# Routing inside attention: gate logits, the first part's row scatter and unequal parts in a mixture-of-experts stage

## The edit

The gate logits move into attention: in each sequence, TensorE also turns the normalized rows of the sequence two before and multiplies them with the gate's weights, ScalarE copies the turned rows, and VectorE adds the bias. The parts become 40 and 24 tiles (48 and 32 with padding). The first part's routing steps are spread over VectorE's steps in sequences 22 to 24, its 40 scatters over sequences 25 to 31 on GpSimd. The rows in DRAM are zeroed from attention's SyncE, and the experts' weights are loaded at its end, into memory that it shares with two of attention's tiles. In the experts' stage the second part's routing is spread over the first 21 tiles, expert numbers are loaded into registers eight at a time, and the loops are unrolled. From tile 56 on the first part's sums stand between the tiles on VectorE, in slices of 4 tiles where they were of 8; ScalarE normalizes the first part.

The diff, cut to its core:

```diff
+PART_T = (40, 24)
...
+    def scatter(self, nc, pool, x1_all, h, tiles):
+
+        for t in tiles:
+            nc.gpsimd.indirect_dma_start(out=self.rows_dram[h], out_offset=bass.IndirectOffsetOnAxis(ap=self.slot_i[:, t:t + 1], axis=0),
+                                         in_=x1_all[:, t, :], in_offset=None).then_inc(self.scattered[h], 16)
...
 # attention, SyncE
+                    if 2 <= b < 2 + SLOT_TILES // RG:
+                        zero_rows(b - 2)
+                    if last:
+                        load_experts()
 # attention, GpSimd
+                SCATTER_FROM = PART_SEQS[0] + 5
+                A_BODY = -(-PART_T[0] // (B - SCATTER_FROM))
...
+                    scatter(b, range(A_BODY // 2))
                     if not last:
                         blocks(b + 1, 1 - par)
                         rel_blocks(b + 1, 1 - par)
+                    scatter(b, range(A_BODY // 2, A_BODY))
 # attention, ScalarE
+                def turned_x1(s, place):
+                    act.wait_ge(routing.x1T_ps, s + 1)
+                    after(act, routing.logit_ps, s - 1)
+                    nc.scalar.copy(routing.xT[:, s % 2], ps_m[:, place, :]).then_inc(routing.x1T_sb, 1)
...
+                            if u == 4 and hh == 0 and b >= 2:
+                                turned_x1(b - 2, 1)
 # attention, VectorE
+                ROUTED = {(2, 3): (0, 1), (2, 4): (2, 3), (2, 6): (4,), (2, 7): (5, 6), (3, 5): (7,), (3, 6): (8, 9), (3, 7): (10, 11, 12),
+                          (4, 2): (13, 14), (4, 3): (15,), (4, 4): (16,), (4, 5): (17, 18), (4, 6): (19,), (4, 7): (20, 21)}
...
+                        if u == 5 and b >= 2:
+                            logit(b - 2, 1)
+                        routing.steps(nc, dve, 0, ROUTED.get((b - PART_SEQS[0], u), ()), ps_m[:, 1, 2 * E * TPB:2 * E * TPB + 2 * E])
 # attention, TensorE
+                def turn_x1(s, place):
+                    pe.wait_ge(x1_ok, s + 1)
...
+                    for t in range(TPB):
+                        last = nc.tensor.transpose(ps_m[:, place, t * P:(t + 1) * P], x1_all[:, s * TPB + t], ident[:])
+                    last.then_inc(routing.x1T_ps, 1)
+
+                def logit(s, place):
...
+                    pe.wait_ge(routing.x1T_sb, s + 1)
+                    for t in range(TPB):
+                        last = nc.tensor.matmul(ps_m[:, place, t * E:(t + 1) * E], routing.xT[:, s % 2, t * P:(t + 1) * P], routing.wg_sb[:],
+                                                start=True, stop=True)
+                    last.then_inc(routing.logit_ps, 1)
...
+                        if u == 3 and b >= 2:
+                            turn_x1(b - 2, 1)
+                        if u == 4 and b >= 2:
+                            logit(b - 2, 1)
 # experts, GpSimd
+                pool.wait_ge(routing.route, ROUTE_OPS + SLOTTED)
+                routing.scatter(nc, pool, x1_all, 1, range(FIRST_T[1], NT))
...
+                pool.wait_ge(y_out, 16 * GROUPS_0)
+                for q in range(EARLY):
                     gather(q)
+                    if q >= 4:
+                        inverse_deviation(q - 4)
...
+                pool.wait_ge(y_out, 16 * GROUPS)
+                for q in range(EARLY, SLICES):
+                    gather(q)
+                    inverse_deviation(q - 2)
 # experts, VectorE
+                    if i % (2 * RG) == 0:
+                        load_experts(i // (2 * RG))
...
+                FIRST_SUM = PART_TILES[0] + 8
+                for i in range(SLOT_TILES):
+                    turned_rows(i)
+                    if i + 1 < SLOT_TILES:
+                        weights(i + 1)
+                    if i >= 2:
+                        outputs(i - 2)
+                    routing.steps(nc, dve, 1, ROUTED.get(i, ()), ps_counts)
...
+                    if i >= FIRST_SUM:
+                        q, k = (i - FIRST_SUM) // 3, (i - FIRST_SUM) % 3
+                        sums(q, ((0,), (1,), (2, 3))[k])
+                        if k == 0 and q >= 3:
+                            shifts(q - 3)
```

More of the change, by code:

```diff
@@ L59, in relative_row, with attention @@
     return min(max(r, 0), 2 * MAX_SEQ - 2)
-def attention(nc, x, wq, bq, wk, bk, wv, bv, wo, bo, rel_tab, x1_all):
+def attention(nc, x, wq, bq, wk, bk, wv, bv, wo, bo, rel_tab, x1_all, routing, arena, w_gate, b_gate, packed_w):
     sem = nc.alloc_semaphore
@@ L238, in normalize, with scatter @@
                                             ALU.mult).then_inc(x1_ok, 1)
+                SCATTER_FROM = PART_SEQS[0] + 5
+                A_BODY = -(-PART_T[0] // (B - SCATTER_FROM))
+                def scatter(b, some):
+                    if b < SCATTER_FROM:
+                        return
+                    if b == SCATTER_FROM and some[0] == 0:
+                        pool.wait_ge(routing.rows_zeroed, 16 * (SLOT_TILES // RG))
+                        pool.wait_ge(routing.route, SLOTTED)
+                        pool.wait_ge(x1_ok, PART_SEQS[0])
+                    first_tile = (b - SCATTER_FROM) * A_BODY
+                    routing.scatter(nc, pool, x1_all, 0, [first_tile + k for k in some if first_tile + k < PART_T[0]])
                 def body(b, par, first, last):
@@ L243, in body @@
                         rel_blocks(0, 0)
+                        routing.constants(nc, pool)
                     else:
@@ L451, in values @@
                     pe.wait_ge(k_sb, b + 1)
+                    after(pe, routing.logit_sb, b - 2)
+                    if b - 1 == PART_SEQS[0] + 3:
+                        pe.wait_ge(routing.route, COUNTS_IN)
                     for t in range(TPB):
@@ L570, in body, with experts @@
                             context(b, par, r)
+                        turn_x1(b - 1, 1)
                         norm(b)
+                        logit(b - 1, 1)
                         output(b)
+                        turn_x1(b, 0)
+                        logit(b, 0)
                 batches(pe, body)
-E, M = 8, 512
+M = 512
 MC = M // P
[L579 to L584, removed]
 WPACK = M + MC * D + MC + D
-def experts(nc, x1_all, w_gate, b_gate, packed_w, x2_dram):
+SLICE = 4
+def experts(nc, x1_all, routing, w_all, x2_dram):
     with ExitStack() as memory:
@@ L597, in experts @@
         sem = nc.alloc_semaphore
[L598 to L612, removed]
+        rows_dram, slot_i, tile_e, scattered = routing.rows_dram, routing.slot_i, routing.tile_e, routing.scattered
+        out_dram = [nc.dram_tensor(f"outputs_by_expert{h}", [PART_TILES[h] * P, D], FP32).ap() for h in range(PARTS)]
         shifted = sb("shifted", [P, NT, E])
@@ L667, in experts @@
[L667 to L685, removed]
@@ L803, in tile, with normalize @@
                     act.wait_ge(hid_ps, i + 1)
-                    if not early(i):
-                        act.wait_ge(y_ps, i - 1)
+                    after(act, y_ps, i - 1)
                     for c in range(MC):
-                        last = nc.scalar.activation(hidden[:, par, c], ps_h[:, par, c], ACT.Relu, bias=b1_st[j][:, c:c + 1])
+                        last = nc.scalar.activation(hidden[:, i % 2, c], ps_h[:, i % 2, c], ACT.Relu, bias=b1_st[i % RG][:, c:c + 1])
                     last.then_inc(hid_ok, 1)
-                sorted_tiles(act, tile)
+                def normalize(q):
+                    act.wait_ge(shift_ok, q + 1)
+                    for t in range(q * SLICE, (q + 1) * SLICE):
+                        last = nc.scalar.activation(x1_all[:, t], x1_all[:, t], ACT.Identity, bias=shift[:, t:t + 1], scale=rstd[:, 1, t:t + 1])
+                    last.then_inc(norm_a, 1)
@@ L811, in _ @@
+                for i in range(SLOT_TILES):
+                    tile(i)
+                    if i == 26:
+                        act.wait_ge(shifted_ok, 1)
+                        nc.scalar.activation(expd[:], shifted[:], ACT.Exp).then_inc(expd_ok, 1)
+                for q in range(EARLY):
+                    normalize(q)
             @block.vector
             def _(dve):
-                dve.wait_ge(weights_in, 32)
-                dve.wait_ge(e_consts, 10)
-                def stage4(i, par):
-                    if not early(i):
-                        dve.wait_ge(turned, i - 1)
-                    nc.vector.tensor_copy(x_stage[:, par], x1_all[:, bass.ds(i * 4, 4), :]).then_inc(staged, 1)
@@ L906, in _, with load_experts, weights @@
-                dve.wait_ge(w_in, 16)
-                weights(0, 0)
-                def turned_rows(i, par):
+                expert_regs = [dve.alloc_register(f"expert{k}") for k in range(2 * RG)]
+                def load_experts(n):
+                    dve.wait_ge(routing.route, NAMED if n * 2 * RG < PART_TILES[0] else ROUTE_OPS + NAMED)
+                    dve.load(expert_regs, tile_e[0:1, n * 2 * RG:(n + 1) * 2 * RG])
+                def weights(i):
+                    if i % (2 * RG) == 0:
+                        load_experts(i // (2 * RG))
```

(116 more changed lines are left out.)

497 lines of the change are left out of this document (235 added, 262 removed).

## What the kernel has to compute

```python
def _L0_attn_ref(x, Wq, bq, Wk, bk, Wv, bv, Wo, bo, rel_emb):
    ...
    scores = jnp.einsum('bhid,bhjd->bhij', q, k) / math.sqrt(dh)
    scores = jnp.clip(scores, -100000.0, 100000.0)
    ...
    scores = scores + jnp.einsum('bhid,ijd->bhij', q, rel_pos)
    attn = jax.nn.softmax(scores, axis=-1)
    ...
    return ctx @ Wo + bo

def _L0_ffn_ref(x, w_gate, b_gate, W1, b1, W2, b2):
    ...
    logits = x_flat @ w_gate + b_gate
    probs = jax.nn.softmax(logits, axis=-1)
    route_p = jnp.max(probs, axis=-1)
    route_idx = jnp.argmax(probs, axis=-1)
    h = jnp.einsum('nd,edm->enm', x_flat, W1) + b1[:, None, :]
    h = jax.nn.relu(h)
    y = jnp.einsum('enm,emd->end', h, W2) + b2[:, None, :]
    out = y[route_idx, jnp.arange(n)] * route_p[:, None]
    return out.reshape(b, t, d)

x = _layernorm(x + _L0_attn_ref(...))
x = _layernorm(x + _L0_ffn_ref(...))
```

## Where the time went without the edit

| | before |
|---|---|
| median of 3 runs | 2702.81 us (2702.79 to 2704.84) |
| the profiled execution | 2700.57 us, its span 2698.9 us |
| TensorE busy | 2194.6 us, 81% |
| VectorE busy | 2042.9 us, 76% |
| ScalarE busy | 1831.2 us, 68% |
| GpSimd busy | 1588.3 us, 59% |

### Profiler output for the unedited kernel

One profiled execution on the slowest core, in us unless ns is written; L12 is line 12 of the kernel. 1 busy time (PEld: TensorE's weight loads), 2 busy tenths in 40 slices (PEclk: granted clock), 3 DMA queues, 4 the chain that ended last, 5 costly groups with the idle time before them and its releaser, 6 DMA issues. The chain is left out here.

```text
span 2698.9 us, 63486 instructions
## 1 busy us (share of the span) xinstructions
PE 2194.6 (81%) x22909; PEld 1506.5 (56%) x22909; DVE 2042.9 (76%) x4695; ACT 1831.2 (68%) x5049; POOL 1588.3 (59%) x1218
## 2 busy tenths in 40 slices
PE   6999999999999998479516878778788887647776
PEld 4666666666666665379504555555555555325554
DVE  5777777777777775246654888889888889779995
ACT  5888888888888885046307888899889898512232
POOL 3444444444444441363444888888888889747775
PEclk9999999999999998589858999999989999767878
DMA  3000000000000002233237888898988889400000
GB/s 88 16 15 14 14 14 14 16 14 14 16 15 14 14 12 93 76 93 90 69 93 149 173 171 166 162 173 165 174 161 171 169 159 174 90 9 12 16 16 20
DMA packets 308707, 211.63 MB, mean 78 GB/s; under 512 B 89505, under 2 KB 303042, under 8 KB 308418
## 3 DMA queue, kind: packets, MB, share of 16 engines
q1 hardware_dynamic: 304322, 199.45, 35.8%
q0 software_dynamic: 4096, 8.40, 1.0%
HBM read 171.58 MB, written 36.18 MB: 77 GB/s over the span
## 5 line engine op out<-in xcount | busy, mean ns | idle before, releaser
L1203 POOL TENSOR_TENSOR hs<-hs,c_rep 128x1024 f32<-128x1024 f32 x256 | 601.8, 2367 | 106.4 <-DVE hs L1398 106.1
L1398 DVE TENSOR_TENSOR_SCAN hs<-decay,ps_bx 128x1024 f32<-128x1024 f32 x256 | 580.8, 2275 | 49.7 <-PE ps_bx L1519 35.7
L284 ACT ACTIVATE probs<-neg_s,neg_max 128x256 f32<-128x256 f32 x1024 | 511.6, 502 | 63.0 <-DVE neg_max L366 62.6
L1326 ACT ACTIVATE decay<-rep,a_sb 128x255 f32<-128x255 f32 x1024 | 431.7, 498 | 108.3 <-DMA rep<-d_dram 102.1
L366 DVE CUSTOM_DVE_ANT_0 neg_s<-clipped,ps_rel 128x256 f32<-128x256 f32 x1024 | 369.0, 417 | 172.7 <-DVE clipped L355 143.8
L1519 PE MATMUL ps_bx<-ident_s,w_bx 128*128 128x128 f32 x2048 | 293.3, 290 | 177.4 <-ACT w_bx L1315 118.8
L292 ACT COPY probsT<-ps_T 128x512 f32<-128x512 f32 x512 | 294.8, 576 | 144.1 <-PE ps_T L490 144.1
L1519 PEld LDWEIGHTS ps_bx<-ident_s,w_bx 128*128 128x128 f32 x2048 | 248.9, 149 | 227.9 <-ACT w_bx L1315 134.0
L355 DVE TENSOR_SCALAR clipped<-ps_qk 128x1024 f32<-128x1024 f32 x256 | 312.1, 1219 | 70.8 <-PE ps_qk L466 65.0
L466 PE MATMUL ps_qk<-kT,q_blk 64*128 64x256 f32 x2048 | 292.3, 404 | 3.3 <-POOL q_blk L193 1.8
L477 PE MATMUL ps_rel<-rel_sb,q_rel 64*32 64x256 f32 x8192 | 281.0, 382 | 6.3 <-POOL q_rel L205 6.0
(11 more groups left out here) (247 smaller groups left out, 3914.6 us busy)
## 6 DMA issues: line engine op xcount, KB each, us to landing
rep<-d_dram SPq DMA_DIRECT2D x512, 256.0 KB, 7.8
q_c<-q_dram SPq DMA_DIRECT2D x512, 8.0 KB
d_dram<-delta SPq DMA_DIRECT2D x32, 256.0 KB, 4.7
rows_by_expert<-zero_rows SPq DMA_DIRECT2D x20, 256.0 KB, 4.0
rows<-rows_by_expert SPq DMA_DIRECT2D x20, 256.0 KB, 2.9
outputs_by_expert<-y_st SPq DMA_DIRECT2D x20, 256.0 KB
w_all<-in_moe_packed_w SPq DMA_DIRECT2D x1, 4624.0 KB, 14.6
x_st<-in_attn_x SPq DMA_DIRECT2D x32, 128.0 KB, 2.1
```

Of the source, the lines that this page charges most:

```text
L284: last = nc.scalar.activation(probs[:, u % 2, n], neg_s[:, u % 2, n], ACT.Exp, scale=-1.0, bias=neg_max[:, u % 2, n:n + 1], accum_out=row_ ...
L1203: nc.gpsimd.tensor_tensor(hs[:, g % HB], hs[:, g % HB], c_rep[:, q % 3].unsqueeze(1).to_broadcast([P, CT, L]), ALU.mult).then_inc(prod_ok, 1)
L1326: last = nc.scalar.activation(decay[:, g % 4, j, 1:], rep[:, h, 4 * j + ks, 1:], ACT.Exp, scale=a_sb[:, 2, at:at + 1])
L1398: nc.vector.tensor_tensor_scan(hs[:, g % HB].rearrange("p j t -> p (j t)"), decay[:, g % 4].rearrange("p j t -> p (j t)"), ps_bx[:, g % 2] ...
```

## Timing with the edit

The kernel now needs 2.8% less time.

| | before | after |
|---|---|---|
| median | 2703.82 us (2702.79 to 2708.95, 4 runs, one of them beside the changed kernel) | 2627.99 us (2625.53 to 2633.36, 4 runs) |
| ratio to before | 1 | 0.9719, 95% interval 0.9698 to 0.9739 |
| span of the profiled execution | 2698.9 us | 2631.6 us |
| TensorE, VectorE, ScalarE, GpSimd busy | 2194.6, 2042.9, 1831.2, 1588.3 us | 2183.8, 2032.5, 1846.1, 1592.4 us |

The kernel is 75.8 us faster.

The account below looks back on a forecast made before the run. TensorE was taken to bound attention, and a chain of logits, routing and scatters the time before the experts' first product. 2702.8 - 97 + 27 + 8 - 24 = 2617 us, 8 times in 10 between 2594 and 2646.

Parts of the forecast that it names:

- The head of the experts' stage: Experts' stage before its first product: logits, routing and 32 scatters leave the chain, 8 to 12 us stay, about 97 us less.
- Attention pays 27 us: Attention, TensorE full: six more passes in each of 32 sequences, 0.7 to 1.1 us each, 21 to 35 us, say 27.
- the forecast's other sentence: Attention: copies on ScalarE and VectorE, the routing steps and the scatters fall into idle time there; no time added for them.
- The tiles grow by 8 us: The 80 tiles: second part's routing and, in the last 24, first part's sums load VectorE beyond TensorE's pace, plus 8 us.
- Behind the tiles 24 us less: After the tiles: 24 gathers for 32, first part's sums and normalization mostly gone, 76 us become about 52, minus 24.
- The strongest way to the other side: Transposes' waits for GpSimd and ScalarE stall TensorE 4 us per sequence, sums stall products: 2720 us; chance of slower 0.025.

## Looking back

### Why the prediction was right, and in which terms it missed

The time forecast was 2617 us, between 2594 and 2646; it is 2628.0. The main cause of the measured outcome is the one forecast: the chain at the head of the experts' stage is gone. With the first part's 40 scatters alone put back there the kernel took 2679.5 us, so they account for 51.5 of the 75.8 us net; with the first part's routing back as well the first turned rows came another 9.0 us later.

- *The head of the experts' stage, forecast at 97 us less, of which 8 to 12 us would stay.* Right: 107.5 us became 10.3, 97.1 less. It could be read off before the change, since on both sides of the stretch stood one mark, and what had to remain was one transfer, one turn and one copy.
- *Attention pays 27 us, 0.7 to 1.1 us for each of 32 sequences, because TensorE is full there.* For the new work this was right in mechanism and size: a steady sequence takes 32.95 us in place of 32.03, and such steps stand in 30 of the 32, so some 27.5 us. With the transposes and products made twice a sequence took 0.66 us more, 0.11 us a pass; the other 0.26 us belong to the two new groups as such. But attention grew by 35.4 us in the profiled execution, and the forecast's other sentence, that the routing steps fall into VectorE's idle time there, failed. Around sequence 24 they cost 4.2 us. Two of them, of 8 columns, met GpSimd's multiplication and took 1.72 and 2.46 us in place of 0.17 us each, then TensorE was idle for 2.17 us and slow for the next groups. With these and the later steps moved to other places the sequence went from 36.7 to 33.1 us, though 1.6 us of this are a fall of the granted clock that this execution alone had. With the first part's scatters and all its routing steps put back to the head of the experts' stage, every sequence from the fourth on took 32.95 us. The page "SBUF — State Buffer" of the Trainium skill, section "Who interferes with whom", says that a VectorE instruction with two inputs in SBUF contends with a GpSimd instruction that reads SBUF, and that the port pair they share is an exclusive lock. By that rule the trace agrees: both operations read two SBUF tiles, and each ended when one of GpSimd's two instructions did.
- *The rest of attention's 35.4 us.* By the time that the second sequence's queries were copied the changed kernel was 3.3 us behind, and 0.4 us come at its end. Of the 3.3 us most are not the change: in the kernel with the inverse deviations taken from GpSimd, whose attention is the same code, they are 0.8 us, and attention grew by 31.4 us there. So this execution's share of the miss is about 4 us, and the routing steps' 2.6.
- *The tiles grow by 8 us, because the first part's sums load VectorE beyond TensorE's pace.* The number was near (9.9), but by luck: the reason is a step that failed. In the last tiles GpSimd, not VectorE, set the pace: four gathers and a pair of operations for the inverse deviations take 7.23 us a round, without idle time, against 5.69 us for three tiles on TensorE, and VectorE waited 1.4 us for the pair in each round. With the pairs taken from GpSimd and more given to VectorE, the stretch from the 57th tile to the last fell from 52.2 to 46.4 us (43.5 before the change). Only 2.9 of the 8.7 us too many were left for VectorE's load, which is their likely reason, as VectorE was busy for 44.7 of these 46.4 us. Over the 56 tiles before, beside which the second part's routing runs, the changed kernel was 1.2 us slower than before, and the kernels that share this part of its code were between 0.4 us faster and 1.4 us slower, so that routing shows no clear cost.
- *Behind the tiles 24 us less, with 24 gathers in place of 32 and the first part's sums gone.* 20.4 us less were measured. The sum counted gathers alone; between them stand GpSimd's pairs, about 1.25 us each: 16 of them, as the slices are of 4 tiles, where before there were 8 of about 1.9 us. With the pairs left out the kernel took 2609.6 us, and 11.1 us of that gain lie behind the tiles. That the smaller second part is what shortens this stretch was right: with equal parts it is 12.3 us longer, and the kernel takes 2646.5 us.
- *The strongest way to the other side, stalls of 4 us in each sequence.* It did not come: a sequence grew by 0.92 us, and TensorE was busy for all 580 us from 120 to 700 us, in attention.

Added up, the terms missed the traces by 8.4 us in attention, 1.9 in the tiles and 3.6 behind them, all to the same side, and about 4 of these 13.9 us belong to the profiled execution; between the medians the sum missed by 11.0 us.

### What to carry to other kernels

A chain of one-by-one GpSimd transfers at the head of a stage is worth moving into the stage before, where that engine idles: 40 scatters cost 51 us there and nothing in attention, while the logits moved along with them took a stage of 43 us away and cost 27.5. When work is laid beside other work, count the chain of every engine in order, GpSimd's too: after such a move the next limit was the engine that issues the gathers, and with a few small operations between them left out the kernel was 18 us faster. Before a difference of a few us between two traces is put down to a change, compare two executions of the same code: here attention alone differed by 4 us. An unequal split, a large first part whose follow-up hides and a small last part whose follow-up cannot, was worth 18.5 us over equal parts, 12.3 of them behind the tiles and 6.5 where the longer second scatter made the 41st tile late.

### What the runs showed of the hardware

- Two VectorE operations of 8 columns, 0.17 us each when alone, took 1.72 and 2.46 us beside a GpSimd multiplication, and ended with GpSimd's two instructions of 2.5 us each. So a tiny operation's price depends on what GpSimd runs.
- The same idle gap of TensorE had two outcomes. In the changed kernel 2.17 us of idle time were followed by groups at the half clock (1.59 and 1.97 us for eight passes), and the sequence took 36.74 us. In the kernel with the pairs taken from GpSimd, whose attention is the same code, 2.15 us of idle time at that place were followed by groups of 1.13 and 1.09 us at the full clock, and the sequence took 35.17. Three more kernels, with 2.15 or 2.16 us of idle time there, kept the full clock too.
- Of the changed kernel's 64 gathers on GpSimd, 30 of the 35 with no copy of the weights beside them took 0.94 to 1.01 us; the 29 beside such a copy of VectorE (0.75 us, 1156 columns, SBUF to SBUF) took 0.95 to 1.59. What counts is when the copy falls: one from 0.49 to 1.24 us after the gather's start made it 1.36 us, one from 0.02 to 0.80 us left it at 0.95. The Trainium skill's page "SBUF — State Buffer", section "SBUF: two separate sides", says that such a copy keeps GpSimd from writing the descriptors of its transfers. The trace agrees for a part of them: of the 29 gathers 16 took 1.22 us or more, and 11 no longer than without a copy; no run here took the copy away. The other five of the 35 took 1.22 to 1.43 us, all of them begun during an addition of VectorE with both inputs in SBUF.
- At the start of attention the same code had two outcomes too. In the changed kernel groups of eight passes took 2.08 us until 38.3 us, and 1.13 to 1.26 from there; with the pairs taken from GpSimd the change came at 32.5 us, before the change to the kernel at 31.7. The second sequence's queries were copied at 42.2, 39.6 and 38.8 us. Why is open.
